# A three-layer hybrid block on one core: order of the first norm's work, of the second output norm and of GpSimd's sums

### What is the reference?

```python
x = x + attention(LN(x))          # 16 heads of 8, causal, relative positions
x = x + ffn(LN(x))                # picks one of 8 experts for each token
x = x + mamba2(LN(x))             # state space layer: chunks of 64, 32 heads of 8
x = x + ffn(LN(x))

def ffn(x):
    scores = einsum('bsh,eh->bse', x, gate_w)
    onehot = one_hot(argmax(scores, -1), 8)
    expert_out = einsum('bsh,efh->bsef', x, expert_w)
    return x + einsum('bsef,bse->bsf', expert_out, onehot)

def mamba2(u):
    z, xBC, dt = split(u @ W_in)
    xBC = silu(causal_conv4(xBC)); dt = softplus(dt + dt_bias)
    y = ssd(x * dt, -exp(A_log) * dt, B, C) * silu(z)
    y = (y - mean(y)) * rsqrt(var(y) + 1e-5) * norm_w + norm_b
    return y @ W_out
```

### What was edited?

On GpSimd, the weighed sums of the first sequence go ahead of the second sequence's base sum. On VectorE, the first sequence's statistics go ahead of the second `project_in`, and the third `project_in` goes behind both scales. At the second output norm `y_apply(1)` goes ahead of `norm_stats(2, 0)`. On ScalarE, the first deviation goes between the copies of the turned outputs, the copy of the first turned norm goes ahead of the second `first_apply`, and later `deviation(2, 0)` goes behind two copies. On TensorE, `turn_o` and `project` go in pairs, the second turn goes behind the third expert unit, and `y_out(3)` goes ahead of `turn(2, 0)`. No instruction is added or removed.

```diff
--- before.py
+++ after.py
@@ -1036,7 +1036,6 @@
 
                     for b in range(GB):
                         base(0, b)
-                    for b in range(GB):
                         add_weighed(0, b)
                     pool.wait_ge(wn_ok, WN_STEPS)
                     for b in range(GB):
@@ -1084,12 +1083,14 @@
                                                    op0=ALU.mult, op1=ALU.mult).then_inc(off0_ok, 1)
 
                 project_in(0)
-                for b in range(GB):
-                    project_in(b + 1)
-                    dve.wait_ge(pja_ok, b + 1)
-                    first_stats(b, b, 0)
-                    first_scale(b, b)
-                for b in range(GB + 1, NB):
+                dve.wait_ge(pja_ok, 1)
+                first_stats(0, 0, 0)
+                project_in(1)
+                dve.wait_ge(pja_ok, 2)
+                first_scale(0, 0)
+                first_stats(1, 1, 0)
+                first_scale(1, 1)
+                for b in range(GB, NB):
                     project_in(b)
                 dve.wait_ge(w_ok, 16 * WEIGHTS)
                 for k in range(DI // P):
@@ -1370,8 +1371,8 @@
                     y_stats(GT - 1)
                     y_spread(1)
                     add_out(0)
+                    y_apply(1)
                     norm_stats(2, 0)
-                    y_apply(1)
                     norm_apply(2, 0)
                     if g + 1 < G:
                         for b in range(GB):
@@ -1404,11 +1405,13 @@
                         nc.scalar.activation(xn[:, n, :], x_all[:, bass.ds(start + n, 1), :].squeeze(1), ACT.Identity, bias=off0[:, n:n + 1],
                                              scale=rs0[:, n:n + 1]).then_inc(x0_ok, 1)
 
-                for b in range(NB):
-                    turned_out(b)
-                for b in range(GB):
-                    first_deviation(b, b)
-                    first_apply(b, b, 0)
+                turned_out(0)
+                turned_out(1)
+                first_deviation(0, 0)
+                turned_out(2)
+                turned_out(3)
+                first_apply(0, 0, 0)
+                first_deviation(1, 1)
                 for g in range(G):
                     def deviation(k, b):
                         e = (g * LNS + k - 1) * GB + b
@@ -1430,8 +1433,10 @@
                                 nc.scalar.activation(weighed[:, j, e, :], bank[2 + u % EX_BANKS][:, e * D:(e + 1) * D], ACT.Copy,
                                                      scale=onehot[:, n, e:e + 1]).then_inc(wgh_ok, 1)
 
-                    for b in range(1 if g else 0, GB):
-                        turned_copy(0, b)
+                    if g == 0:
+                        turned_copy(0, 0)
+                        first_apply(1, 1, 0)
+                    turned_copy(0, 1)
                     for b in range(GB):
                         weigh(0, b)
                     def silu(j):
@@ -1558,9 +1563,9 @@
                     if g + 1 < G:
                         for b in range(GB):
                             first_deviation((g + 1) * GB + b, b)
-                    deviation(2, 0)
                     for p in range(GT // 4, GT // 2):
                         y_turned_copy(p)
+                    deviation(2, 0)
                     turned_copy(2, 0)
                     deviation(2, 1)
                     weigh(1, 0)
@@ -1591,11 +1596,11 @@
                                                 start=True, stop=True)
                     last.then_inc(pj_ok, 1)
 
-                turn_o(0)
-                for b in range(NB):
-                    if b + 1 < NB:
-                        turn_o(b + 1)
+                for b in range(0, NB, 2):
+                    turn_o(b)
+                    turn_o(b + 1)
                     project(b)
+                    project(b + 1)
 
                 for k in range(DI // P):
                     last = nc.tensor.matmul(bank[7][:, 0:D], w.nb[:, k:k + 1].to_broadcast([P, P]), w.wo[:, k, :], start=(k == 0), stop=(k == DI // P - 1))
@@ -1643,10 +1648,11 @@
                     if g == 0:
                         turn(0, 0)
                     gate_scores(0, 0)
-                    turn(0, 1)
                     if g == 0:
                         pe.wait_ge(pass_ok, 1)
-                    experts(0, 0)
+                    experts(0, 0, 0, 3)
+                    turn(0, 1)
+                    experts(0, 0, 3)
                     gate_scores(0, 1)
                     experts(0, 1)
                     def conv_in(j):
@@ -1875,8 +1881,8 @@
                     y_turn(2)
                     y_turn(3)
                     y_out(2)
+                    y_out(3)
                     turn(2, 0)
-                    y_out(3)
                     gate_scores(1, 0)
                     experts(1, 0, 0, 6)
                     turn(2, 1)
```

### What did one profiled run look like?

How to read it: one execution, slowest core, us unless ns; L and a number is a source line. 1 busy time by engine, 2 the same in 40 slices (tenths; PEclk the granted TensorE clock), 3 DMA queues, 4 the chain that set the end, 5 groups by cost and what they waited for, 6 DMA issues and landing times. The chain is left out here.

```text
span 603.1 us, 20781 instructions
## 1 busy us (share of the span) xinstructions
PE 519.4 (86%) x7916; PEld 342.0 (57%) x7916; DVE 440.9 (73%) x1635; ACT 345.0 (57%) x745; POOL 198.0 (33%) x193
## 2 busy tenths in 40 slices
PE   3607999999999999999999768878989988879886
PEld 2404666666666666676666644545656536446662
DVE  6623777767777777777776359887988888778867
ACT  2703666666676666667666443768754437587531
POOL 5006613233321223332220315005853440048623
PEclk9966999999999999999999879899998987999979
DMA  5787643344444334444410360010000100010001
GB/s 155 233 246 187 156 111 97 76 113 127 123 117 104 89 86 117 127 121 114 101 48 3 101 162 1 0 27 15 4 2 2 35 1 2 17 24 4 2 1 35
DMA packets 40062, 46.49 MB, mean 77 GB/s; under 512 B 7057, under 2 KB 31313, under 8 KB 40017
## 3 DMA queue, kind: packets, MB, share of 16 engines
q1 hardware_dynamic: 39252, 44.61, 28.2%
q10 hardware_dynamic: 765, 1.28, 0.6%
HBM read 38.66 MB, written 7.21 MB: 76 GB/s over the span
## 5 line engine op out<-in xcount | busy, mean ns | idle before, releaser
L717 PE MATMUL psum<-rel,qd 128*32 128x256 f32 (+9 forms) x2048 | 126.2, 348 | 19.7 <-DMA ks<-k_parts 19.7
L554 POOL TENSOR_TENSOR qd<-qr,cst 128x512 f32<-128x512 f32 (+1 forms) x32 | 76.2, 2382 | 166.6 <-DMA qr<-q_late 145.6
L757 PE MATMUL psum<-cst,pr 128*128 128x128 f32 x640 | 98.3, 284 | 0.4 <-ACT pr L662 0.4
L671 ACT ACTIVATE pt<-psum 128x128 f32<-128x128 f32 (+3 forms) x128 | 55.7, 435 | 69.5 <-PE psum L757 66.4
L757 PEld LDWEIGHTS psum<-cst,pr 128*128 128x128 f32 x640 | 67.7, 140 | 27.9 <-issue 24.2
L620 DVE COPY pt<-psum 128x128 f32<-128x128 f32 (+3 forms) x128 | 62.3, 487 | 19.7 <-PE psum L757 18.8
L717 PEld LDWEIGHTS psum<-rel,qd 128*32 128x32 f32 x2048 | 45.7, 111 | 49.4 <-issue 38.3
L614 DVE TENSOR_REDUCE negm<-psum 128x1 f32<-128x32 f32 (+9 forms) x160 | 52.5, 339 | 23.5 <-PE psum L736 14.4
L730 PE MATMUL psum<-ks,qs 96*32 96x32 bf16 (+15 forms) x1024 | 68.7, 283 | 0.0
L662 ACT ACTIVATE pr<-pr,negm 128x352 f32<-128x352 f32 (+2 forms) x96 | 58.9, 646 | 8.2 <-DVE negm L602 8.2
L1640 PE MATMUL psum<-ex_sb,c_xnT 128*128 128x512 f32 x128 | 60.9, 623 | 2.7 <-DVE res L1164 2.7
(11 more groups left out here) (192 smaller groups left out, 874.6 us busy)
## 6 DMA issues: line engine op xcount, KB each, us to landing
qr<-q_late SPq DMA_DIRECT2D x15, 768.0 KB, 6.7
rel<-in_relx SPq DMA_DIRECT2D x16, 272.0 KB, 5.7
qr<-q_late SPq DMA_DIRECT2D x15, 256.0 KB, 4.0
q_parts<-qpt SPq DMA_DIRECT2D x4, 768.0 KB, 5.0
cum_l<-in_head_sel SPq DMA_DIRECT2D x8, 384.0 KB, 7.9
qs<-q_parts SPq DMA_DIRECT2D x15, 192.0 KB
qs<-q_parts SPq DMA_DIRECT2D x15, 128.0 KB
k_parts<-kpt SPq DMA_DIRECT2D x12, 128.0 KB, 4.5
```

The lines of the kernel that those rows point to most:

```text
L554: nc.gpsimd.tensor_tensor(qd[i][:, blocks, :].rearrange("p k (b a) -> p b k a", a=QB), qr[i][:, :, :].rearrange("p b (k a) -> p b k a", a= ...
L671: nc.scalar.activation(pt[t][:, :, r, :], t_bank[m % T_BANKS][:, 0:(t + 1) * P].rearrange("p (j m) -> p j m", m=P), ACT.Copy).then_inc(ev[ ...
L717: last = nc.tensor.matmul(to[row:row + 32, 0:hi - lo], qd[i][:, first // QB, 32 * c:32 * c + 32], rel[i][:, N - first + lo:N - first + hi] ...
L757: last = nc.tensor.transpose(t_bank[m % T_BANKS][:, j * P:(j + 1) * P], pr[n][:, j * P:(j + 1) * P], ident)
```

### How fast was the old version?

| | us |
|---|---|
| median of 3 runs | 608.79 |
| lowest and highest | 607.68, 609.13 |
| the profiled execution, its own time | 604.95 |
| its span in the trace | 603.1 |

### What happened to the run time?

The kernel now needs 1.4% less time.

The changed kernel took 598.08 us (median of 4 runs, 597.33 to 600.55) where the kernel before took 608.23 us beside it: ratio 0.986, interval 0.9823 to 0.9897. Run again later, beside further runs of the kernel before, it took 598.39 us against 604.26 us: ratio 0.992, interval 0.9881 to 0.9959. It is faster; by how much differs between the two sets. Ratios and averages here are of fast runs alone: they leave out single runs more than 1.5% above the fastest of the same kernel.

The account below looks back on a forecast made before the run. It took the kernel as bound by a chain hopping between engines, not by one engine's throughput. Gains of 5.0 + 1.2 + 1.6 + 0.5 = 8.3 us, less 0.5 us for new waits, gave 601.0 us, range 597.8 to 605.0.

Parts of the forecast that it names:

- The head: Start of the mix: ScalarE's copy 3 us earlier, some 2 more if the clock stays high; expert sums 5.0 us sooner.
- The second output norm: Its apply ahead of the next norm's statistics: TensorE served 1.2 us sooner; 1.2 us first group, 1.6 us second.
- The next norm's own apply: At the second output norm: comes 0.6 us later, behind output matmuls that TensorE has to do anyway.
- GpSimd's sums ahead of the next base: Group boundary: removes VectorE's 1.39 us wait; the delayed second turn makes ScalarE's weighing about 0.9 us later, leaving 0.5 us.
- The 0.5 us taken off for new waits: Whole kernel: 0.5 us subtracted from the summed gains for waits that take the place of those removed.
- The way to slower: ScalarE's first deviation before the last two copies starves TensorE; low clock into expert stages, 611 us; chance of slower 0.04.

Follow-up runs that it names:

- head alone: The kernel before with the change's whole head edits only, the second turn late in the first group only; 604.61 us against 607.39 us, ratio 0.9946.

### Why was the prediction right?

The main cause of the gain is at the head of the mix: ScalarE copies the first turned norm before it applies the second one, so TensorE waits 0.69 us for it instead of 2.87, and its clock, which stood at the lower level for nearly 7 us behind the long hole, stands there for 3 us or not at all. With only the copy put back behind the second apply, the hole was 2.61 us, the gate matmuls took 1.87 us instead of 1.06, and the second sequence's argmax came 4.42 us later; that kernel gained 3.5 us on the kernel before beside it, and the whole change 10.2 and 5.9.

Point by point:

- The head, forecast at 5.0 us, 3 by order and 2 by the clock. The first expert sum came 6.10 us sooner in one trace of the changed kernel and 4.61 in another, so the sum was right. That the clock would then stay high held in two of five traces with the new head; in the other three it fell again behind the short hole, for 3 us. The split was off, too. With the clock full through the whole head in both kernels (the kernel before got there with 16 turns in the hole that nobody reads), order alone was worth 2.35 us at the first expert sum and 1.48 at the second sequence's argmax. With the clock low at the projections in both, as in two traces with the old head (27.78 and 27.54 us to that argmax) and three with the new (24.63, 24.63 and 25.08), the head was worth 2.9 us. The 5.62 us of the first pair compares a trace with low clock in the head against one with none, which is partly luck. By medians the head alone gained 2.8 us.
- The second output norm, forecast at 1.2 us in the first group and 1.6 in the second. The second turn of y came 1.17 us sooner against the first output sum, in both groups. From that sum to the argmax of the group's last experts the first group took 18.15 and 18.38 us in the two traces of the changed kernel, against 19.19: 1.0 and 0.8 us. From it to the end the second group took 29.01 and 28.84 us, against 30.57: 1.6 and 1.7 us. Over all ten traces the first stretch averages 18.2 us with the new order and 19.3 with the old, the second 29.0 and 30.4. Made alone, this part took 604.7 us where the kernel before took 607.1. The next norm's own apply came 0.85 us later against the first output sum, where the forecast had 0.6.
- GpSimd's sums ahead of the next base, forecast at 0.5 us. This step missed. VectorE's wait for GpSimd fell from 1.39 to 0.68 us, but the stretch from the last experts' argmax to the next group's statistics took 18.77 and 18.41 us in the two traces, against 18.39: nothing gained. The late second turn of that group took it back: ScalarE weighed 0.9 us after the choice of experts was there, as the forecast had counted, but that cost the whole gain and not two thirds of it. With that turn put back ahead of the experts the stretch took 17.90 us, so GpSimd's order alone is worth 0.5 us there, or 0.8 against 18.70 in the kernel with head and output norm but the old GpSimd order. By medians it may be worth more: those two gained 8.7 and 3.7 us on the kernel before, each on its own chip. No pair on one chip settles it.
- The 0.5 us taken off for new waits: the lead shrank by 0.64 us between the second argmax and the first output sum in the first trace, by 2.13 us in the second, where the granted clock was 0.50 over six microseconds at the state space layer's first matmuls. Kernels without any change in that stretch spread as much: 83.4 to 85.6 us, where the changed one took 84.2 and 85.7. The stretch from the second group's first statistics to its first output sum was 1.0 us shorter in the first trace, a term that the forecast lacks; kernels with the old order there took 82.4 to 83.9 us beside 84.16 and 83.15, so this too may be chance.
- The way to slower, TensorE starved by ScalarE's early deviation so that the low clock lasts into the experts: TensorE waited 1.15 us for the two late copies, and no run of the changed kernel was near 611 us.

The forecast took 7.8 us off the time. The two comparisons gave 10.2 and 5.9 us, so the size of the gain is settled no closer than that, and the 598.08 us of the first is close to the lower end of the stated range, 597.8. Neither says how the parts share it: head alone 2.8 us, output norm alone 2.4, both 3.7, all but the copy's place 3.5, each with an interval of about 2 us to either side. That the head is the largest part rests on the marks in the traces, where the new head made 2.7 to 5.6 us of the 4.0 to 9.9 by which the mix was shorter. Taken over the runs with a clock on record, 61 of the kernel before average 606.6 us at a mean granted clock of 0.948, 11 of the changed kernel 599.1 us at 0.961. Within each of nine kernels the time falls as the clock of the run rises, by 3.3 us for 0.01 (one slope fitted to all). By that, 0.013 x 3.3 / 0.01 = 4.3 us of the 7.6 us go with the clock and 3.3 us stay at equal clock. That is a fit, not an experiment, and it mixes the chips: the kernel before took 604.6 us on one of them at a clock of 0.950 and 607.4 us on the other two at 0.948 on average, more than the slope gives. That the long idle time ahead of the gate matmuls brings the low clock was shown by the copy put back and by the filled hole. Why the clock fell at the projections in six of ten traces, with the same instructions ahead of it, no run here settles. The Trainium skill, TensorE: Matmul & The Clock Gate, Part 1 on the clock gate, says that the monitor behind the gate runs free of the kernel's start, so that the number of slow matmuls differs from run to run. The traces agree: one program showed 0.50 and 1.00 in the same six microseconds of work.

### What carries over to other kernels?

Where engines hand small pieces to each other, look for a short copy that TensorE waits for, standing behind a longer operation of a tile that nobody needs yet, and look at what the matmuls for that tile then wait for: the copy moved alone left a new hole of 0.63 us at them and gained 1.8 us. A shorter hole shortened the time at the lower clock from nearly 7 us to 3 or none; it did not keep the clock up in every run. Compare windows of granted clock before two traces are subtracted, and take the size of a gain of about 1% from many runs beside the old kernel on the same chip: two traces of one program differed by 4 us here, and the kernel before by 3 us between chips. When a wait is shortened, follow what the same edit delays; at the group boundary 0.7 us less waiting for GpSimd brought nothing, and with the late turn of the second group undone the mix was 1.6 us shorter than with the whole change (253.81 against 255.45 us, one trace each).

### What did the runs show of the hardware?

- The granted clock of single runs of the kernel before went from 0.934 to 0.959, and the changed kernel's mix took 255.45 and 259.43 us in two traces. More of the head's low clock than expected lay at the projections, where it came in one trace of the changed kernel and stayed away in the other, and cost 1.63 us at the copy of the turned norm in the kernel before (13.67 against 12.04 us, with the fillers still ahead).
- A hole of 2.6 to 2.9 us on TensorE was followed by nearly 7 us at the lower level in all three traces that had one at the head (0.57 over 8 us). Two holes of 0.6 to 0.7 us were followed by 3 us of it in four traces (0.57 over 4 us in one), all with low clock at the projections, and by none in two (1.00), which had full clock there.
- Sixteen turns of 128x128 that nobody reads, 1.91 us of them, kept the clock at 1.00 in the one trace of it and brought 2.1 us at the first expert sum behind them.
